# Expert loads placed between the stores of normalised rows, in place of five ahead of the first store

## The chip, the cores and the metric

The kernel runs on one core of one Trainium2 chip. The metric is the device time of one launch in microseconds (us). The engines are TensorE (PE), VectorE (DVE), ScalarE (ACT), GpSimd (POOL) and SyncE (SP), which here only issues transfers. The core's 16 DMA engines move the data.

## What is computed

Four batches of 256 rows of width 512 go through one block: a layer norm modulated by a condition, a masked mixing matrix with an exact gelu and a gated residual, a second modulated layer norm, and a mixture of 32 experts of which every row takes its two best.

```python
mod = (_silu(L0_c) @ L0_wmod).reshape(L0_c.shape[0], 6, 1, -1)
sa, ca, ga, sb, cb, gb = ...
h = _layernorm(x, axis=-1) * (1 + ca) + sa
x = x + ga * _L0_attn_ref(h, w1, w2, b2, sparse_mask)
h = _layernorm(x, axis=-1) * (1 + cb) + sb
logits = xf @ gate_w.T                      # xf: the rows of h, 1024 x 512
w, idx = jax.lax.top_k(logits, 2)
w = jax.nn.softmax(w, axis=-1)
out = sum over experts of combine[:, e, None] * (xf @ W[e].T + b[e])
x = x + gb * out
```

## The kernel before

The 1024 rows are eight tiles of 128 rows, numbered n = 0 to 7. Every engine has a program of its own, written out by hand; engines meet only in semaphores, and an engine that waits holds up all that stands behind it in its own program.

The first stage (0 to 50 us) makes the mixing matrix and the condition's rows. In the second (50 to 104 us) the tiles pass one after another through: `attention(n)` on PE, `gelu(n)` on ACT, `add_attn(n)` on DVE, the second norm's mean and variance (`second_mean`, `squares` on ACT, `second_rstd` on POOL), and `scale_rows(n)` on DVE, which writes the normalised tile into `h2`. From there PE transposes it (`transposes2(n)`, L1211), ACT copies the transpose to `g` (`copy_h2t`, L511), PE makes the 32 gate scores (`logits(n)`, L1218), and DVE picks the two best (`pick(n)`, L750). DVE's program stands in this order: `scale_rows(2)`, `ht_lo_part(3)`, `add_attn(4)`, `pick(0)`, `scale_rows(3)`, `pick(1)`, `add_attn(5)`, ..., `scale_rows(4)`. PE's stands: `attention(4)`, `mod_row(7)`, `transposes2(2)`, `logits(1)`, `attention(5)`, `transposes2(3)`. `transposes2(2)` waits for `pick(0)`, because both use the same bank of `ps_t`.

The tile `h2` has two buffers, used in turn. Each normalised tile is also stored by SP to `h2_rows` in DRAM (`store_h2`, L374), from where the last stage gathers rows per expert. So `scale_rows(n)` for n of 2 and more may overwrite a buffer only when the store of tile n - 2 has landed (the semaphore `h2_written`). It also waits for `rstd2` of its tile (L1033 on POOL).

In the third stage (about 104 to 125 us) the rows' places in the experts' lists are made, and in the fourth (125 to 232 us) the 32 experts follow each other: gather 96 rows, transpose, 24 matmuls of 128x512, scatter. Each expert's weights are 1 MB. They lie in a ring of ten slots: eight in `raw` (slots 0 to 7), two in `bc`. The slots 2 to 7 first hold blocks of `wmod` for the condition (`mod_row`), and `reload(u, job)` waits until PE has used that block (`m_done`) before it loads expert u there. From expert 10 on a load waits until its slot has been split by DVE (`lo_ready`). All the transfers named in this paragraph and the last, but for gathers and scatters, are issued by SP and go through one DMA queue, each spread over the 16 DMA engines.

Ahead of the place that changes SP issues the two condition rows `SB` and `CB` spread over all partitions (L324, two transfers of 256 KB and two of 768 KB) and `load_unit(7)`, 1 MB of `wmod` that `mod_row(7)` needs.

Of the kernel before, what the change touches and what calls it, by code (L numbers as in the profile page):

```python
# [54 lines left out]
GA, SB, CB, GB = range(4)  # L55

ROW_SA, ROW_CA, COL_SA, COL_CA = range(4)
ROW = {GA: 4, SB: 5, CB: 6, GB: 7}
# [13 lines left out]
def adaln_moe(nc, x, w1, w2t, b2, maskt, gatet, wexp, bexp, ct, wmod, consts, out):  # L73
    ctx = ExitStack()
    with ctx:
# [239 lines left out]
        def slot(s):  # L315

            return raw[:, s, :] if s < FIRST else bc[:, (SB, CB)[s - FIRST], :, :].rearrange("p b d -> p (b d)")
# [17 lines left out]
        def _(sp):  # L335
# [32 lines left out]
            def load_expert(e, u):  # L368
                sp.dma_start(slot(u), wexp[bass.ds(e, 1), :, :].rearrange("a p n -> (a p) n")
                             ).then_inc(raw_landed[u], 16)  # L370

            def store_h2(n):
                sp.wait_ge(h2_ready, n + 1)
                sp.dma_start(h2_rows[n * P:(n + 1) * P, :], h2[:, n % 2, :]).then_inc(h2_written[n % 2], 16)  # L374

            def reload(u, job):
                sp.wait_ge(m_done, job + 1)
                load_expert(u, u)
# [9 lines left out]
            load_unit(FIRST - 1)  # L388
            sp.wait_ge(lo_ready, 2 * SPLIT)
            load_expert(0, 0)  # L390
            load_expert(1, 1)
            reload(2, ROW_SA)
            reload(3, ROW_CA)
            reload(4, ROW[GA])
            for n in range(NT):
                store_h2(n)
                if n < 3:
                    u = 5 + n
                    reload(u, {5: ROW[SB], 6: ROW[CB], 7: ROW[GB]}[u])
            for u in range(FIRST, RING):  # L400
                load_expert(u, u)
            with sp.Fori(1, TURNS) as i:
# [1060 lines left out]
```

## Time and profile before

| | |
|---|---|
| median of 3 runs | 267.83 us (267.37 to 268.48) |
| the profiled execution, its own time | 266.66 us |
| its span, first to last instruction | 264.7 us |
| PE busy | 191.0 us (72%) |
| DVE busy | 178.6 us (67%) |
| ACT busy | 146.1 us (55%) |
| POOL busy | 125.0 us (47%) |
| granted clock of PE, mean | 0.845 |
| moved by DMA | 67.08 MB, mean 253 GB/s |

The busy shares are means over stages that have different limits, so they don't tell what a stage waits for. The chain of work that ended last does: it goes back from the last instruction, at each step to what released it. The granted clock of PE has two levels, 1.00 (2.4 GHz) and 0.50 (1.2 GHz).

### The profile page before, as it was taken

What the parts mean: (1) busy time and instruction counts of PE and PEld (TensorE: products, weight loads), DVE (VectorE), ACT (ScalarE), POOL (GpSimd) and SP (SyncE); (2) the same over time, 40 slices, a digit from 0 to 9 for tenths busy, and PEclk for the clock granted to TensorE, in tenths of its full rate; (3) what the DMA queues carried; (4) which work ended last, traced back from release to release, by engine and by line L of the source; (5) the groups of instructions that cost most, each with busy time, mean ns of one, the idle gap of its engine ahead of it and who ended that gap; (6) DMA issues with size and microseconds to landing.
All of it is one profiled execution on the core that took longest, in us unless ns stands there. A gap on an engine that the chain in (4) does not pass through costs nothing.

```text
span 264.7 us, 3532 instructions
## 1 busy us (share of the span) xinstructions
PE 191.0 (72%) x1042; PEld 139.2 (53%) x1042; DVE 178.6 (67%) x277; ACT 146.1 (55%) x228; POOL 125.0 (47%) x131
## 2 busy tenths in 40 slices
PE   0698499098059967774999999999999999940000
PEld 0587477076056746653667767677676776710000
DVE  0827916341271777676479979889898898825993
ACT  3427558518002245311689989899898998602510
POOL 0020542401000313238786878788797572762671
PEclk9999779779856996555899999999999999995555
DMA  5999941699990115507989999999998631029932
GB/s 157 398 400 339 368 155 59 253 417 425 414 373 4 40 40 182 228 2 262 319 280 358 359 341 361 369 352 350 372 366 327 256 132 38 23 70 360 372 136 81
DMA packets 20155, 67.08 MB, mean 253 GB/s; under 512 B 3565, under 2 KB 4077, under 8 KB 15789
## 3 DMA queue, kind: packets, MB, share of 16 engines
q1 hardware_dynamic: 15416, 56.22, 57.4%
q0 software_dynamic: 4400, 9.52, 10.8%
q10 hardware_dynamic: 324, 1.18, 1.4%
q8 instruction: 6, 0.10, 0.1%
q14 instruction: 9, 0.07, 0.1%
HBM read 60.34 MB, written 10.75 MB: 269 GB/s over the span
## 4 chain that ended last, share of the span: by engine, by line
PE 56%; DMA 20%; DVE 12%; issue 6%; ACT 3%; POOL 1%; SPq 1%; POOLq 0%; DVEq 0%; ACTq 0%
PE ps_m L1156 11%; PE ps_m L1154 11%; PE ps_m L1155 11%; DMA h_rows<-h 7%; PE ps_t L1336 4%; PE ps_t L1231 4%; PE ps_t L1218 3%; DMA raw<-y_rows 2%; DMA bc<-mod_rows 2%; PE ps_y L1353 2%; DMA attn_hi<-h_rows,slot_at 2%; DMA raw<-in_w2t 2%; DMA mod_rows<-bc 2%; DVE raw L985 2%; PE ps_y L1154 1%
## 5 line engine op out<-in xcount | busy, mean ns | idle before, releaser
L682 DVE TENSOR_TENSOR w_lo<-raw,w_hi 128x1024 fp32r<-128x1024 f32 x56 | 70.8, 1285 | 13.5 <-ACT w_hi L452 13.4
L452 ACT CAST w_hi<-raw 128x1024 fp32r<-128x1024 f32 x56 | 57.2, 1052 | 6.7 <-DMA raw<-in_w 2.9
L1154 PE MATMUL ps_m<-w_hi,ht_hi 128*96 128x512 f32 x128 | 52.4, 409 | 0.0
L1156 PE MATMUL ps_m<-w_hi,ht_lo 128*96 128x512 f32 x128 | 50.7, 396 | 0.0
L1155 PE MATMUL ps_m<-w_lo,ht_hi 128*96 128x512 f32 x128 | 50.6, 395 | 0.0
L1156 PEld LDWEIGHTS ps_m<-w_hi,ht_lo 128*96 128x96 f32 x128 | 20.9, 163 | 8.9
L1154 PEld LDWEIGHTS ps_m<-w_hi,ht_hi 128*96 128x96 f32 x128 | 21.0, 164 | 6.9
L1155 PEld LDWEIGHTS ps_m<-w_lo,ht_hi 128*96 128x96 f32 x128 | 21.0, 164 | 6.7
L500 ACT ACTIVATE act<-ps_y 128x512 f32<-128x512 f32 x8 | 4.8, 594 | 35.0 <-PE ps_y L1202 35.0
L889 DVE TENSOR_TENSOR ht_lo<-ps_t,ht_hi 128x384 fp32r<-128x384 f32 x32 | 17.6, 551 | 6.9 <-ACT ht_hi L605 4.3
L1211 PE MATMUL ps_t<-cst,h 128*128 128x128 f32 x32 | 6.7, 345 | 21.0 <-DVE top_at L751 14.4
L1067 POOL DMA_INDIRECT attn_hi<-h_rows,slot_at x14 | 17.3, 1233 | 7.5 <-DVE slot_at L865 3.9
L1071 POOL DMA_INDIRECT y_rows<-g,slot_at x14 | 15.8, 1126 | 5.8 <-issue 4.6
L1082 POOL TENSOR_TENSOR xs<-xs,h 128x512 f32<-128x512 f32 x8 | 15.3, 1908 | 5.6 <-DVE h L907 5.5
L605 ACT CAST ht_hi<-ps_t 128x384 fp32r<-128x384 f32 x30 | 14.4, 479 | 5.7 <-PE ps_t L1336 5.7
L1032 POOL TENSOR_SCALAR rstd<-square 128x1 f32<-128x1 f32 x8 | 1.6, 206 | 31.7 <-ACT act L504 31.7
L715 DVE TENSOR_TENSOR act<-act,bc 128x512 f32<-128x512 f32 x8 | 5.5, 687 | 16.5 <-ACT act L500 16.5
L742 DVE SCALAR_TENSOR_TENSOR h<-xs,less_mean,bc 128x512 f32<-128x512 f32 x8 | 6.0, 751 | 15.3 <-DMA h_rows<-h 10.5
L1211 PEld LDWEIGHTS ps_t<-cst,h 128*128 128x128 f32 x32 | 4.3, 170 | 22.5 <-issue 12.4
L1144 POOL TENSOR_TENSOR xs<-xs,raw 128x512 f32<-128x512 f32 x7 | 11.4, 1631 | 9.1 <-DVE raw L988 9.1
L682 DVE TENSOR_TENSOR w_lo<-bc,w_hi 128x1024 fp32r<-128x1024 f32 x12 | 14.3, 1214 | 1.2 <-ACT w_hi L452 1.2
L1067 POOL DMA_INDIRECT attn_lo<-h_rows,slot_at x12 | 12.8, 1070 | 3.7 <-issue 3.7
(156 smaller groups left out, 413.2 us busy)
## 6 DMA issues: line engine op xcount, KB each, us to landing
raw<-in_wexp SPq DMA_DIRECT2D x26, 1024.0 KB, 13.7
raw<-in_wmod SPq DMA_DIRECT2D x6, 1024.0 KB, 13.4
bc<-in_wexp SPq DMA_DIRECT2D x6, 1024.0 KB, 11.0
raw<-y_rows SPq DMA_DIRECT2D x8, 512.0 KB, 7.8
xs<-in_x SPq DMA_DIRECT2D x4, 512.0 KB, 13.6
h_rows<-h SPq DMA_DIRECT2D x8, 256.0 KB, 2.6
out<-xs SPq DMA_DIRECT2D x8, 256.0 KB, 2.3
bc<-mod_rows SPq DMA_DIRECT2D x2, 768.0 KB, 8.8
```

Source lines behind the costliest of these rows:

```text
L452: s.copy(w_hi[:, u % 2, c, :], slot3(slot)[:, c, :]).then_inc(hi_ready, 1)
L605: s.copy(column_part(ht_hi, k), gathered_t(k)).then_inc(xt_hi_done, 1)
L682: d.tensor_tensor(w_lo[:, j % 2, c, :], slot3(slot)[:, c, :], w_hi[:, j % 2, c, :].bitcast(F32), ALU.subtract).then_inc(lo_ready, 1)
L889: d.tensor_tensor(column_part(ht_lo, k), gathered_t(k), column_part(ht_hi, k).bitcast(F32), ALU.subtract).then_inc(xt_lo_done, 1)
L1067: q7.indirect_dma_start(ring_g[s], None, h2_rows, bass.IndirectOffsetOnAxis(ap=at, axis=0), bounds_check=T - 1, oob_is_err=False).then_inc ...
L1071: q7.indirect_dma_start(y_rows, bass.IndirectOffsetOnAxis(ap=at, axis=0), rows, None, bounds_check=K * T - 1, oob_is_err=False).then_inc(d ...
L1082: q7.tensor_tensor(xs[:, n, :], xs[:, n, :], bias_row, ALU.add).then_inc(bias_added, 1)
L1144: q7.tensor_tensor(xs[:, n, :], xs[:, n, :], raw[:, n, 0:D], ALU.add).then_inc(out_ready, 1)
L1154: t_.matmul(out_, l_hi(c), r_hi(c), start=(c == 0), stop=False)
L1155: t_.matmul(out_, l_hi(c), r_lo(c), start=False, stop=False)
L1156: ins = t_.matmul(out_, l_lo(c), r_hi(c), start=False, stop=(c == NC - 1 and not more))
L1211: ins = t_.transpose(ps_t[:, 2 + n % 2, c * P:(c + 1) * P], h2[:, n % 2, c * P:(c + 1) * P], ident)
```

## The change

Before, SP issues the loads of experts 0 to 4 ahead of the store of tile 0, then one load behind each of the stores of tiles 0 to 2. After, only expert 0 stands ahead of the first store; experts 1 and 2 follow it, and one load (experts 3 to 7) follows each of the stores of tiles 1 to 5. The stores of tiles 6 and 7 and the loads of experts 8 and 9 end the row as before. The same transfers are issued, each under the same semaphore conditions.

```diff
             load_unit(FIRST - 1)
             sp.wait_ge(lo_ready, 2 * SPLIT)
             load_expert(0, 0)
-            load_expert(1, 1)
-            reload(2, ROW_SA)
-            reload(3, ROW_CA)
-            reload(4, ROW[GA])
             for n in range(NT):
                 store_h2(n)
-                if n < 3:
-                    u = 5 + n
-                    reload(u, {5: ROW[SB], 6: ROW[CB], 7: ROW[GB]}[u])
+                if n == 0:
+                    load_expert(1, 1)
+                if n < 6:
+                    reload(2 + n, (ROW_SA, ROW_CA, ROW[GA], ROW[SB], ROW[CB], ROW[GB])[n])
             for u in range(FIRST, RING):
                 load_expert(u, u)
```

SP's program of before, from the last block of `wmod` (L339) on; `raw<-in_wexp` is the load of one expert, `h_rows<-h` the store of one normalised tile, and the brackets name the semaphore that an issue waits for:

```order
L339 DMA raw<-in_wmod 128x4x512
L369 DMA raw<-in_wexp 128x2048 [waits lo_ready]
L369 DMA raw<-in_wexp 128x2048
L369 DMA raw<-in_wexp 128x2048 [waits m_done] x3
L374 DMA h_rows<-h 128x512 [waits h2_ready]
L369 DMA raw<-in_wexp 128x2048 [waits m_done]
```

Five loads stand between the last block of `wmod` and the first store. SP's program of the changed kernel at the same place:

```order
L339 DMA raw<-in_wmod 128x4x512
L369 DMA raw<-in_wexp 128x2048 [waits lo_ready]
L374 DMA h_rows<-h 128x512 [waits h2_ready]
L369 DMA raw<-in_wexp 128x2048
L369 DMA raw<-in_wexp 128x2048 [waits m_done]
L374 DMA h_rows<-h 128x512 [waits h2_ready]
L369 DMA raw<-in_wexp 128x2048 [waits m_done]
L374 DMA h_rows<-h 128x512 [waits h2_ready]
```

One load stands ahead of the first store, three ahead of the second and four ahead of the third. The other engines' programs are the same in both kernels.

## Rows read from the trace of the kernel before

**Rows 1.** The page, part 4: the chain that ended last, by line, share of the span.

```profile
PE ps_m L1156 11%; PE ps_m L1154 11%; PE ps_m L1155 11%; DMA h_rows<-h 7%; PE ps_t L1336 4%; PE ps_t L1231 4%; PE ps_t L1218 3%; DMA raw<-y_rows 2%; DMA bc<-mod_rows 2%; PE ps_y L1353 2%; DMA attn_hi<-h_rows,slot_at 2%; DMA raw<-in_w2t 2%; DMA mod_rows<-bc 2%; DVE raw L985 2%; PE ps_y L1154 1%
```

**Rows 2.** That chain in order of time (start, us, what), second stage.

```profile
53.20 17.91 DMA h_rows<-h
71.23 0.76 DVE h L742
```

**Rows 3.** Timeline of SP's issues (start, us, what, count), 46 to 103 us.

```profile
47.41 4.43 SPq L369 DMA_DIRECT2D raw<-in_wexp  x5
...
50.56 1.27 SPq L369 DMA_DIRECT2D raw<-in_wexp  x1
...
53.20 0.33 SPq L374 DMA_DIRECT2D h_rows<-h  x1
...
55.99 0.33 SPq L374 DMA_DIRECT2D h_rows<-h  x1
...
77.16 25.20 SPq L374 DMA_DIRECT2D h_rows<-h  x5
```

**Rows 4.** DMA: issues of 47.4, 50.6, 53.2, 56.0, 89 us; last number: us to landing.

```profile
raw<-in_wexp SPq DMA_DIRECT2D x1, 1024.0 KB, 13.0
...
raw<-in_wexp SPq DMA_DIRECT2D x1, 1024.0 KB, 19.9
...
h_rows<-h SPq DMA_DIRECT2D x1, 256.0 KB, 17.9
...
h_rows<-h SPq DMA_DIRECT2D x1, 256.0 KB, 18.2
...
h_rows<-h SPq DMA_DIRECT2D x1, 256.0 KB, 2.0
```

**Rows 5.** Timeline of DVE, 71 to 77 us; brackets: idle before, and releaser.

```profile
71.23 0.75 DVE L742 SCALAR_TENSOR_TENSOR h<-xs,less_mean,bc 128x512 f32<-128x512 f32 x1 [10.54 <-DMA h_rows<-h]
...
75.46 0.19 DVE L751 FIND_INDEX8 top_at<-top,ps_t 128x8 uint32<-128x32 f32 x1
75.59 0.75 DVE L742 SCALAR_TENSOR_TENSOR h<-xs,less_mean,bc 128x512 f32<-128x512 f32 x1
```

**Rows 6.** Timeline of POOL: the end of `second_rstd(2)`.

```profile
63.74 0.57 POOL L1033 TENSOR_TENSOR rstd<-rstd,half 128x1 f32<-128x1 f32 x1
```

**Rows 7.** Timeline of PE: `transposes2(1)` and `transposes2(2)`.

```profile
59.46 0.60 PE L1211 MATMUL ps_t<-cst,h 128*128 128x128 f32 x4
...
75.80 1.08 PE L1211 MATMUL ps_t<-cst,h 128*128 128x128 f32 x4 [10.61 <-DVE top_at L751]
```

**Rows 8.** Timeline of ACT: `gelu(4)`, `gelu(5)` and `gelu(6)`.

```profile
64.21 0.60 ACT L500 ACTIVATE act<-ps_y 128x512 f32<-128x512 f32 x1 [0.82 <-PE ps_y L1202]
...
84.24 0.60 ACT L500 ACTIVATE act<-ps_y 128x512 f32<-128x512 f32 x1 [18.09 <-PE ps_y L1202]
...
89.72 0.60 ACT L500 ACTIVATE act<-ps_y 128x512 f32<-128x512 f32 x1 [3.70 <-PE ps_y L1202]
```

**Rows 9.** Stretches: length, busy PE, PEld, DVE, ACT, POOL; granted clock, DMA share, GB/s.

```profile
46.70:49.50 2.80, 0.00 (x0) 0.00 (x0) 1.12 (x1) 2.13 (x5) 2.09 (x5) 1.00 0.42 118
50.00:53.20 3.20, 0.00 (x0) 0.00 (x0) 1.53 (x3) 0.64 (x2) 0.76 (x2) 0.50 0.94 389
53.20:56.40 3.20, 3.17 (x10) 2.69 (x11) 2.69 (x5) 0.00 (x0) 0.66 (x1) 0.50 1.03 405
56.60:65.00 8.40, 8.40 (x73) 6.48 (x71) 1.39 (x3) 5.51 (x11) 0.96 (x3) 1.00 1.02 423
...
65.20:70.00 4.80, 0.00 (x0) 0.00 (x0) 0.00 (x0) 0.95 (x4) 0.75 (x2) 1.00 1.00 408
...
75.80:83.50 7.70, 7.70 (x24) 6.22 (x24) 1.76 (x5) 0.00 (x0) 0.00 (x0) 0.50 0.39 160
...
101.00:125.00 24.00, 15.85 (x75) 13.54 (x73) 17.64 (x54) 7.13 (x10) 9.83 (x9) 0.50 0.50 178
...
128.50:200.00 71.50, 71.50 (x355) 49.32 (x354) 63.72 (x67) 62.81 (x90) 57.44 (x47) 1.00 0.99 348
```

## The prediction, before the changed kernel had run

> **What bounds the kernel now.** I read the page's chain that ended last before anything else. It is mostly matmuls of the experts' stage, but one item in it is neither arithmetic nor a weight: 7% of the span is the store of a normalised tile to DRAM [rows 1]. In the chain by time that is a single store, 17.91 us from 53.20, and the DVE instruction that it releases at 71.23 [rows 2]. On DVE that instruction is the first half of `scale_rows(2)`, and DVE stood idle for 10.54 us before it [rows 5], so DVE had been ready since 60.7. It needs the buffer of `h2` that tile 0's store still reads.
>
> Why the store takes 17.9 us is seen in SP's issues and their landings. A store issued into an empty queue lands in 2.0 us [rows 4]. This one was issued behind five expert loads, the first at 47.41, the last at 50.56 [rows 3]. Those two landed 13.0 and 19.9 us after their issue [rows 4], which is at 60.4 and 70.5. So four loads of 1 MB took 10.1 us, 2.5 us each, and the store landed at 53.2 + 17.9 = 71.1, 0.6 us behind the last of them. The second store tells the same: issued at 55.99 behind one more load [rows 3], it landed 18.2 us later [rows 4], at 74.2, which is 71.1 + 2.5 + 0.6. The queue thus lands its transfers in the order of issue, at 2.5 us for 1 MB and 0.6 us for a tile, and the DMA engines were busy all of that time (share 1.00 at 408 GB/s) [rows 9].
>
> While DVE waits, PE waits too: idle 10.61 us before `transposes2(2)` [rows 7]. In that pause its clock fell from 1.00 to 0.50, and it stayed at 0.50 for the whole of the next stretch of 7.70 us, in which PE was busy all the time [rows 9]. That is a second price of the same wait.
>
> **The change, part by part.**
>
> *Loads of experts 1 to 4 leave the place ahead of the first store.* What stands ahead of it is then the load of expert 0 alone, landing at 60.4 as now, since nothing ahead of that load is altered. The store lands at 60.4 + 0.6 = 61.0. `scale_rows(2)` is then held by something else: its variance. `second_rstd(2)` on POOL ends at 63.74 + 0.57 = 64.31 [rows 6]; nothing on the way to it waits for a store. DVE starts at about 64.3 in place of 71.23: **6.9 us** earlier. The store has 3.3 us to spare. From there DVE's program is the same to the end of `pick(0)`, at 75.65 before [rows 5], and PE's `transposes2(2)`, which waits for that, moves from 75.80 to 68.9.
>
> *PE's clock in the tile that follows.* PE now pauses from 65.2 to 68.9, 3.7 us in place of 10.6. `transposes2`, `logits` and `attention` of one tile, up to the gelu that reads the result, took from 59.46 to 64.21 at level 1.00, that is 4.75 us, and from 75.80 to 84.24 at level 0.50, 8.44 us [rows 7, 8]. So up to 3.7 us more are to be had. In the earlier pause that began at 46.7 the level was 1.00 for 2.8 us and 0.50 after 3.3 us; in the later one it was still 1.00 after 4.8 us [rows 9]. A pause of 3.7 us lies between, and either may come. If the clock falls and comes back as it did after the first pause, where PE worked 3.20 us at 0.50 before it had 1.00 again [rows 9], half of those 3.2 us is lost, and 3.7 - 1.6 = 2.1 us is the gain. The bounds are 0 (low throughout, as now) and 3.7; I take **2.5 us**, nearest to the case of the short pause, with some weight for a clock that doesn't fall at all.
>
> *Three loads ahead of the second store, four ahead of the third.* In the queue's order: expert 1 at 63.5, expert 2 at 66.0, the second store at 66.6. `scale_rows(3)` needs it; it stood at 75.59 right behind `pick(0)` [rows 5], so now at 68.7: 2.1 us to spare. Expert 3 then lands at 69.1 and the third store at 69.7, needed by `scale_rows(4)`, which comes behind `gelu(5)`, now at 84.24 - 9.4 = 74.8 at the earliest [rows 8]. The later stores each have one load in front of them, so at most 3.1 us where they had 2.0, and two tiles' time before their buffer is wanted: 2 x 5.48 us, by the spacing of `gelu(5)` and `gelu(6)` [rows 8]. I price these at nothing.
>
> *Loads that move back.* Each load also waits now for the store ahead of it to be issued. The last, expert 7, comes behind the store of tile 5. The stores end by 77.16 + 25.20 = 102.4 before [rows 3] and some 9 us sooner after, and the experts' stage starts at 125 before and at about 116 after. So even expert 7 has over 20 us more than its 2.5, and experts 8 and 9, which are issued behind the last store in both kernels, have what they had. Without that cover each late load would cost up to 2.5 us. `reload` also waits until PE has used the block; the last of them, for `mod_row(7)`, is used when PE falls idle at 65.2 [rows 9], long before its load is due, so that adds no wait. SP has nothing else to do in between.
>
> *Is the gain kept to the end?* From 75.8 on every stage hangs on the one before it through DVE's, PE's and SP's programs, none of which changes, and the experts' stage is bound by PE, busy 71.50 of 71.50 us [rows 9]. An earlier start moves it whole. What may differ is the clock between 101 and 125, where PE is busy 15.85 us at level 0.50 [rows 9]: one stretch as long as that of 3.2 us at the other level there is worth 1.6 us, either way. I enter 0 and keep 1.6 for the range.
>
> **The sum.** 6.9 + 2.5 = 9.4 us. The profiled execution took 266.66 us with a span of 264.7, so it would take 257.3 and span 255.3. The median of the runs, 267.83, lies 1.2 us above that execution, and I forecast it: 267.83 - 9.4 = **258.4 us**.
>
> **A rule weighed.** The four transfers issued from 47.41 to 55.99 landed in the order of their issue, at 60.4, 70.5, 71.1 and 74.2 [rows 3, 4]. The Trainium skill, "DMA: Bandwidth & Descriptors", section "Two DMAs through the same engine are not ordered", says that descriptors of one queue of one engine start in order but are pipelined, and that nothing orders transfers across the 16 engines. By that alone a store's landing needn't follow from its place in the queue, and the time would be 267.8, the third rival below; the trace has the stores at 0.6 us behind the load ahead of them both times.
>
> **The rivals.**
>
> 1. *The clock doesn't fall in the short pause.* Then the whole 3.7 us come back: 267.8 - 6.9 - 3.7 = 257.2, and 255.6 if the stretch from 101 to 125 gains its 1.6 too. For it: level 1.00 still after 4.8 us without a matmul. Against: 0.50 after 3.3 us in the first pause [rows 9].
>
> 2. *Another store takes the place of the one removed.* If loads and stores in turn flow at half the rate seen (5 us a load), the second store lands at 61.0 + 10 + 1.2 = 72.2 instead of 66.6, so `scale_rows(3)` starts 3.5 us late, and the time is at most 258.4 + 3.5 = 261.9; slower still, and a third store joins it. Against: the two stores among loads cost only their own 0.6 us.
>
> 3. *The place in the queue doesn't matter*, because a store's data or its completion is held up by something else in that stretch. Then nothing moves: 267.8. Against: both landings fit the sum of bytes ahead.
>
> 4. *Slower: every store is late.* Four tiles (4 to 7) wait for a store that now has a load in front. It decides from the point where a load and a store together take more than the 5.5 us between tiles plus a quarter of the gain, 5.5 + 9.4 / 4 = 7.9 us, against 3.1 us by the rows. At 9 us the price is 4 x 3.5 = 14, and the time 267.8 - 9.4 + 14 = 272.4.
>
> **How the numbers follow.** Forecast (257.5 to 260.5) 0.55; rival 1 (255 to 257.5) 0.22; rival 2 (260.5 to 266.4) 0.15; rival 3 0.05; rival 4 0.03. The range of 255.0 to 262.0 takes in the forecast with the clock's bounds (267.8 - 6.9 - 0 = 260.9 at its upper end), rival 1 and the near half of rival 2, about 0.84. A measurement of this kernel can tell a difference of about 0.5%, 1.3 us, from none. Faster by more than that: 0.55 + 0.22 + 0.15 = 0.92; within it 0.05; slower 0.03.
>
> **What would show it.** In the profile of the changed kernel the chain should have no store of 17.9 us. DVE's idle time ahead of `scale_rows(2)` should be about 3.6 us, ended by POOL's L1033, not by `h_rows`; the first store should land about 8 us after its issue, the second 10 to 11. PE's pause before `transposes2(2)` should be about 3.7 us, and the gelu that follows come 5 to 6.3 us after that transpose where it came 8.44. The experts' stage should start some 9 us earlier and take as long as before. The prediction is wrong if a store still ends DVE's wait, if PE stays at 0.50 through the whole next tile, or if the pause only moves to a later tile.

## The result, and the profile after

| | before | changed | ratio, 95% interval |
|---|---|---|---|
| median | 267.6 us (4 runs, 265.93 to 268.48) | 260.36 us (4 runs, 259.8 to 261.16) | 0.9739 [0.9684, 0.9794] |
| profiled execution, its span | 266.66, 264.7 us | 260.41, 258.6 us | |

The change makes the kernel 7.2 us faster. (Ratios leave out the few runs in a slower state of the chip; medians are of all runs.) The forecast was 9.4 us, and a time of 258.4 within 255.0 to 262.0. In the page's chain that ended last the store of a tile, 7% before [rows 1], is gone:

```profile
PE ps_m L1151 12%; PE ps_m L1153 12%; PE ps_m L1152 12%; PE ps_t L1228 5%; PE ps_t L1333 5%; PE ps_t L1215 3%; DMA raw<-y_rows 3%; DMA raw<-in_w2t 3%; PE ps_y L1350 2%; DMA attn_hi<-h_rows,slot_at 2%; DMA bc<-mod_rows 2%; DVE raw L982 2%; DMA mod_rows<-bc 2%; PE ps_y L1151 2%; PE ps_y L1152 2%
```

(The changed kernel's loop is three lines shorter, so what is L1033 in the kernel before is L1030 here.) The issues of SP in the changed kernel (start, us): expert 0, and the stores of tiles 0, 1 and 2.

```profile
48.05 1.66 SPq L369 DMA_DIRECT2D raw<-in_wexp  x1
...
53.40 0.32 SPq L374 DMA_DIRECT2D h_rows<-h  x1
...
56.19 0.33 SPq L374 DMA_DIRECT2D h_rows<-h  x1
...
66.81 0.33 SPq L374 DMA_DIRECT2D h_rows<-h  x1
```

The same four in the view of DMA issues; the last number is the time from issue to landing.

```profile
raw<-in_wexp SPq DMA_DIRECT2D x1, 1024.0 KB, 12.5
...
h_rows<-h SPq DMA_DIRECT2D x1, 256.0 KB, 7.9
...
h_rows<-h SPq DMA_DIRECT2D x1, 256.0 KB, 10.6
...
h_rows<-h SPq DMA_DIRECT2D x1, 256.0 KB, 3.5
```

Expert 0 lands at 60.6 and the first store at 61.3, where it landed at 71.1 [rows 3, 4]; the second at 66.8, the third at 70.3. Now the engines that waited, from the timeline of the changed kernel: `second_rstd(2)` on POOL, `scale_rows(2)` on DVE, `gelu(5)` on ACT, `transposes2(2)` on PE.

```profile
64.63 0.57 POOL L1030 TENSOR_TENSOR rstd<-rstd,half 128x1 f32<-128x1 f32 x1
...
65.24 0.75 DVE L739 SCALAR_TENSOR_TENSOR h<-xs,less_mean,bc 128x512 f32<-128x512 f32 x1 [3.67 <-POOL rstd L1030]
...
77.12 0.60 ACT L497 ACTIVATE act<-ps_y 128x512 f32<-128x512 f32 x1 [10.07 <-PE ps_y L1199]
...
69.81 1.09 PE L1208 MATMUL ps_t<-cst,h 128*128 128x128 f32 x4 [3.73 <-DVE top_at L748]
```

DVE waits 3.67 us where it waited 10.54, and for the variance, not the store [rows 5]. `scale_rows(2)` starts 71.23 - 65.24 = 6.0 us sooner, `transposes2(2)` 75.80 - 69.81 = 6.0 us, and `gelu(5)` 84.24 - 77.12 = 7.1 us [rows 5, 7, 8]. Last, stretches of the changed kernel, in the columns of [rows 9] (the third number from the end is the granted clock):

```profile
53.40:58.00 4.60, 4.57 (x13) 3.80 (x14) 2.69 (x5) 0.00 (x0) 0.66 (x1) 0.50 1.05 415
...
66.10:68.20 2.10, 0.00 (x0) 0.00 (x0) 2.10 (x3) 0.94 (x4) 1.15 (x2) 1.00 0.97 390
68.50:69.80 1.30, 0.00 (x0) 0.02 (x1) 1.23 (x7) 0.00 (x0) 0.66 (x2) 0.50 0.49 129
69.80:75.20 5.40, 5.39 (x19) 4.82 (x20) 1.79 (x5) 0.00 (x0) 0.00 (x0) 0.50 0.91 347
75.50:90.00 14.50, 12.78 (x67) 9.30 (x66) 8.75 (x23) 5.45 (x13) 2.13 (x7) 1.00 0.48 158
92.50:118.00 25.50, 16.62 (x77) 14.35 (x78) 18.96 (x58) 7.60 (x11) 10.69 (x10) 0.50 0.48 167
118.50:122.90 4.40, 4.40 (x13) 2.90 (x13) 0.87 (x2) 1.52 (x2) 3.48 (x4) 0.50 0.92 309
123.30:195.00 71.70, 71.70 (x356) 49.48 (x355) 64.19 (x68) 62.93 (x91) 56.24 (x45) 1.00 0.98 349
```

PE's clock fell in the short pause too, between 68.2 and 68.5, and came back some 5.5 us into the next tile. At the start of the experts' stage PE works 4.40 us at 0.50. The row of before that answers to this one is

```profile
125.60:128.00 2.40, 2.40 (x8) 1.65 (x7) 0.56 (x1) 0.48 (x1) 1.79 (x3) 0.50 0.90 347
```

So the two traces part like this: 6.0 us from the store, 1.1 from the clock in tile 2, 0 in between (the first 512-column matmul of the experts' stage at 118.52 against 125.60, 7.1 us sooner), and 1.0 lost again where the experts start with 4.4 in place of 2.4 us of half pace. That makes 6.1, the difference of the spans. The last of these is scatter between executions as far as the traces tell: in those of the experiments the half pace there lasted 2.3 to 5.2 us. The medians differ by 7.2, since the profiled execution of before lies about 1 us below its median and that of the changed kernel on its own.

### The profile page after: what moved, and what is told of

The parts are those of the page before. It is cut to its first block, busy times and chain, and to the rows that moved or that the text cites. A ratio compares the mean times of both kernels' runs of the same rounds, so it can differ in the third digit from the quotient of the medians.

```text
span 258.6 us, 3532 instructions
## 1 busy us (share of the span) xinstructions
PE 191.2 (74%) x1042; PEld 139.5 (54%) x1042; DVE 178.5 (69%) x277; ACT 145.9 (56%) x228; POOL 124.8 (48%) x131
## 4 chain that ended last, share of the span: by engine, by line
PE 60%; DMA 13%; DVE 12%; issue 6%; ACT 5%; POOL 2%; SPq 1%; POOLq 0%; DVEq 0%; ACTq 0%
PE ps_m L1151 12%; PE ps_m L1153 12%; PE ps_m L1152 12%; PE ps_t L1228 5%; PE ps_t L1333 5%; PE ps_t L1215 3%; DMA raw<-y_rows 3%; DMA raw<-in_w2t 3%; PE ps_y L1350 2%; DMA attn_hi<-h_rows,slot_at 2%; DMA bc<-mod_rows 2%; DVE raw L982 2%; DMA mod_rows<-bc 2%; PE ps_y L1151 2%; PE ps_y L1152 2%
## 5 line engine op out<-in xcount | busy, mean ns | idle before, releaser
L1068 POOL DMA_INDIRECT y_rows<-g,slot_at x14 | 14.3, 1025 | 7.6 <-issue 4.4
L1029 POOL TENSOR_SCALAR rstd<-square 128x1 f32<-128x1 f32 x8 | 2.4, 306 | 31.3 <-ACT act L501 31.2
L1068 POOL DMA_INDIRECT y_rows<-y_more,slot_at x9 | 11.1, 1230 | 7.3 <-ACT y_more L607 5.4
L1017 POOL TENSOR_SCALAR rstd<-mv 128x2 f32<-128x2 f32 x4 | 2.0, 507 | 25.6 <-DVE mv L688 25.6
## 6 DMA issues: line engine op xcount, KB each, us to landing
h_rows<-h SPq DMA_DIRECT2D x8, 256.0 KB, 2.8
out<-xs SPq DMA_DIRECT2D x8, 256.0 KB, 2.3
```

The lines of the kernel that those rows point to most:

```text
L1068: q7.indirect_dma_start(y_rows, bass.IndirectOffsetOnAxis(ap=at, axis=0), rows, None, bounds_check=K * T - 1, oob_is_err=False).then_inc(d ...
```

## The experiments

The theory: the first store lands behind what stands ahead of it in SP's queue, 2.5 us for each load, and this costs time only from the point where the variance of tile 2 is ready; behind the wait comes PE's clock as a second price. All ratios are against runs of the kernel before made with them.

**How many loads may stand ahead.** One more than in the change:

```diff
             load_expert(0, 0)
+            load_expert(1, 1)
             for n in range(NT):
                 store_h2(n)
-                if n == 0:
-                    load_expert(1, 1)
```

> The changed kernel with one more load, of expert 1, put back ahead of the first store. Theory (the store's place in the queue counts only until the variance of tile 2 is ready): in the changed kernel the first store landed at 61.3 us and the variance was ready at 65.2. One load more adds 2.5 us, so the store lands at 63.8, still before 65.2, and DVE's wait before the second norm of tile 2 is again ended by POOL's L1030. Time as the changed kernel, 260.4 within 1 us. Rival (each load ahead of the store costs its 2.5 us): 262.9.

Measured: 260.02 us, ratio 0.9753 [0.9706, 0.9800]. The trace is of the slowest of its five runs, 262.03. The store was issued at 53.22 and landed 10.3 us later, at 63.5. DVE's row, and the stretch from `transposes2(2)` on:

```profile
64.42 0.75 DVE L738 SCALAR_TENSOR_TENSOR h<-xs,less_mean,bc 128x512 f32<-128x512 f32 x1 [3.66 <-POOL rstd L1029]
```

```profile
69.00:77.00 8.00, 8.00 (x25) 6.38 (x25) 1.76 (x5) 0.00 (x0) 0.00 (x0) 0.50 0.74 284
```

DVE still waits for POOL, so the load costs nothing, as the theory has it; the rival's 2.5 us don't appear in the median. In this trace the whole next tile ran at 0.50.

Four ahead (experts 0 to 3):

```diff
             load_expert(0, 0)
+            load_expert(1, 1)
+            reload(2, ROW_SA)
+            reload(3, ROW_CA)
             for n in range(NT):
                 store_h2(n)
-                if n == 0:
-                    load_expert(1, 1)
-                if n < 6:
+                if 2 <= n < 6:
```

> The changed kernel with the loads of experts 1, 2 and 3 put back ahead of the first store. Theory: the store lands at 61.3 + 3 x 2.5 = 68.8 us, 3.6 us after the variance of tile 2, and it ends DVE's wait again. Tile 2 starts 3.6 us later than in the changed kernel, and PE's pause grows from 3.7 to 7.3 us, so that the next tile of PE takes up to 8.4 us where it took 7.3: 260.4 + 3.6 + 0 to 1.1 = 264.0 to 265.1. Rival (only the order of loads and stores counts, not how many loads are ahead): as before, 267.6, or as the changed kernel, 260.4.

Measured: 264.66 us, ratio 0.9924 [0.9889, 0.9959]. The store was issued at 52.70 and landed after 15.7 us, at 68.4, and DVE waits for it:

```profile
68.51 0.75 DVE L740 SCALAR_TENSOR_TENSOR h<-xs,less_mean,bc 128x512 f32<-128x512 f32 x1 [7.87 <-DMA h_rows<-h]
```

The time lies inside the range that the theory gave, and both rivals' times, 267.6 and 260.4, lie outside its interval. Two, four and five loads ahead gave 260.0, 264.7 and 267.0 in runs made together, and one load 260.4: nothing from one to two, 4.6 us more for the next two loads, 2.3 for the fifth. Three were not tried.

**A late second store.** Six loads between the first and the second store:

```diff
                 if n == 0:
                     load_expert(1, 1)
-                if n < 6:
-                    reload(2 + n, (ROW_SA, ROW_CA, ROW[GA], ROW[SB], ROW[CB], ROW[GB])[n])
+                    for u, job in zip(range(2, 7), (ROW_SA, ROW_CA, ROW[GA], ROW[SB], ROW[CB])):
+                        reload(u, job)
+                if n == 1:
+                    reload(7, ROW[GB])
```

> The changed kernel with experts 1 to 6 all loaded right behind the first store, ahead of the second, and expert 7 behind the second. It measures what a late second store costs. The second store is issued at 56.2 us behind six loads: it lands at 61.3 + 6 x 2.5 + 0.6 = 76.9 us where it landed at 66.8. The second norm of tile 3 then starts at 77 in place of 69.6. Theory (that norm has slack until PE wants its transpose at 77.0): the transpose moves to 77 + 1.6 = 78.6, and the time is 260.4 + 1.6 = 262.0. Rival (no slack, the store's lateness counts whole): 260.4 + 7.4 = 267.8.

Measured: 263.27 us, ratio 0.9855 [0.9820, 0.9890]. By the two ratios that is 0.0116, about 3.1 us, over the changed kernel, with an error of about 1.7. The timeline has DVE's `scale_rows(3)` waiting for the store, issued at 56.91 and 20.5 us under way, and PE's `transposes2(3)` behind it:

```profile
77.49 0.75 DVE L741 SCALAR_TENSOR_TENSOR h<-xs,less_mean,bc 128x512 f32<-128x512 f32 x1 [7.53 <-DMA h_rows<-h]
...
79.59 1.09 PE L1210 MATMUL ps_t<-cst,h 128*128 128x128 f32 x4 [2.19 <-DVE top_at L750]
```

So 7.5 us of DVE's wait become 2.2 of PE's: the slack is there, and the rival's 267.8 is out. The price looks like more than the 1.6 us expected, though the error just allows that. In the trace the clock fell again in that pause of 2.2 us and stayed at 0.50 until 85.8:

```profile
77.45:79.00 1.55, 0.00 (x0) 0.00 (x0) 1.47 (x3) 1.55 (x3) 0.00 (x0) 1.00 0.69 278
79.25:79.55 0.30, 0.00 (x0) 0.00 (x0) 0.30 (x3) 0.00 (x0) 0.19 (x1) 0.50 0.13 48
79.60:85.70 6.10, 6.10 (x21) 5.33 (x22) 4.00 (x13) 0.00 (x0) 1.07 (x2) 0.50 0.23 87
```

So another tile ran at half pace, 7.7 us from `transposes2(3)` to its gelu where the changed kernel took 5.6. Here the pause cost about as much again as its length.

**The same loads, the store on another queue.** The kernel before, with the first store issued by ACT:

```diff
             for n in range(NT):
-                store_h2(n)
+                if n == 0:
+                    sp.wait_ge(h2_ready, 1)
+                else:
+                    store_h2(n)
...
             squares(1)
+            a.wait_ge(h2_ready, 1)
+            a.dma_start(h2_rows[0:P, :], h2[:, 0, :]).then_inc(h2_written[0], 16)
             gelu(3)
```

> The kernel before with one edit: the first store is issued by ACT on its own queue, behind its squares of tile 1, in place of SP's queue; SP's five loads stay ahead, and SP still waits for the tile before it issues expert 5. Theory (a transfer waits for what stands ahead in its own queue): the store shares the DMA engines with one load at a time and lands 1 to 4 us after its issue at 53.4, so the variance of tile 2 ends DVE's wait, and the time is that of the changed kernel, 260.4 within 1.5 us. Rival (it waits because the DMA engines are full with loads, whatever the queue): it lands at about 71 and the time is 267.6.

Measured: 260.25 us, ratio 0.9789 [0.9727, 0.9851], the same as the changed kernel within what the intervals can tell, with all five loads still ahead in SP's queue. From its view of DMA issues, expert 0 (issued by SP at 47.44) and the store (by ACT at 53.15), and from its timeline `scale_rows(2)`:

```profile
raw<-in_wexp SPq DMA_DIRECT2D x1, 1024.0 KB, 13.5
...
h_rows<-h ACTq DMA_DIRECT2D x1, 256.0 KB, 8.0
```

```profile
64.61 0.75 DVE L747 SCALAR_TENSOR_TENSOR h<-xs,less_mean,bc 128x512 f32<-128x512 f32 x1 [3.66 <-POOL rstd L1038]
```

What costs is the place in the queue, not the amount of loads in flight. The second store, which stays in SP's queue behind six loads here, still holds DVE up:

```profile
74.35 0.75 DVE L747 SCALAR_TENSOR_TENSOR h<-xs,less_mean,bc 128x512 f32<-128x512 f32 x1 [5.31 <-DMA h_rows<-h]
```

PE waits only 0.20 us for that, which again is the slack of the second store.

One figure missed: the store took 8.0 us, not 1 to 4. It landed at 61.2, 0.3 us after expert 0, which had been issued 5.7 us ahead of it on the other queue, and ahead of experts 1 to 4. The Trainium skill, "DMA: Bandwidth & Descriptors", section "Queues, rings and completion order", says that the write which raises a transfer's semaphore lands only after every earlier write of the same DMA engine, across its queues.
**The clock alone.** The changed kernel with PE's pause filled by matmuls whose result nobody reads:

```diff
             mod_row(7, ROW[GB])
+            pe.wait_ge(m_read, ROW[CB] + 1)
+            for _ in range(16):
+                t_.matmul(ps_m[:, 0, :], attn_hi[:, 0, 0:P], attn_hi[:, 0, :], start=True, stop=True)
             transposes2(2)
```

> The changed kernel with 16 matmuls of 128x512 added on PE behind mod_row(7), in the pause of 3.7 us before the transposes of tile 2; their result is read by nobody. It measures the clock term alone. In the changed kernel's trace that pause took the clock to 0.50, and the tile from its transpose to its gelu took 7.3 us; with the level at 1.00 it took 4.75 (rows of before). Theory: PE stays at 1.00, the gelu comes 2.6 us sooner, and the time is 260.4 - 2.6 = 257.8. Rival (the added work only delays the transposes, or the clock doesn't follow PE's pauses): 260.4 or a little more.

Measured: 256.98 us, ratio 0.9618 [0.9565, 0.9670], 3.4 us below the changed kernel. Its stretches, the pause and the tile behind it:

```profile
66.00:69.90 3.90, 3.90 (x24) 2.94 (x17) 3.79 (x10) 1.15 (x4) 2.10 (x3) 1.00 0.81 286
69.90:74.60 4.70, 4.70 (x27) 3.67 (x26) 1.80 (x5) 0.00 (x0) 0.00 (x0) 1.00 0.93 322
```

`transposes2(2)` comes at 69.92 as without the matmuls, and `gelu(5)` at 74.67, after 4.75 us where it was 7.31. The gain is 0.8 us above the 2.6 expected, within what the intervals can tell. The same fill, 46 matmuls in the pause of 10.6 us of the kernel before (`range(46)` in the diff above):

> The kernel before, five loads ahead of the first store as they were, with 46 matmuls of 128x512 added on PE behind mod_row(7), in its pause of 10.6 us; their result is read by nobody. It parts the two prices of the wait: DVE still waits for the store until 71, but PE's clock stays at 1.00. Theory: the transposes of tile 2 stay at 75.8, and the tile from there to its gelu takes 4.75 us where it took 8.44: 267.3 - 3.7 = 263.6. The move of the loads and the clock together are then worth 6.9 + 3.7 in full, which the changed kernel with its pause filled has shown (257.0). Rival (the clock's price is smaller than the rows of before say, or the matmuls slow the transfers): 266 to 268.

Measured: 264.86 us, ratio 0.9911 [0.9871, 0.9951]. From its timeline:

```profile
71.97 0.75 DVE L742 SCALAR_TENSOR_TENSOR h<-xs,less_mean,bc 128x512 f32<-128x512 f32 x1 [10.03 <-DMA h_rows<-h]
...
81.65 0.60 ACT L500 ACTIVATE act<-ps_y 128x512 f32<-128x512 f32 x1 [14.27 <-PE ps_y L1202]
```

DVE's wait is about what it was, and the tile takes 4.7 us, from the transposes at 76.93 to 81.65, where it took 8.44. But only 2.2 of these 3.7 us arrive in the median. This profiled execution, 266.76 us, lies near the upper end of its runs (263.56 to 267.07) and shows where they can go. Its `transposes2(1)` comes at 60.71, 1.2 us later than before, although its program up to there is the same. PE waits 1.3 us longer for a gather (this run, then before):

```profile
124.19 0.90 PE L1339 MATMUL ps_t<-cst,attn_hi 96*128 96x96 f32 x4 [4.67 <-DMA attn_hi<-h_rows,slot_at]
...
124.99 0.90 PE L1336 MATMUL ps_t<-cst,attn_hi 96*128 96x96 f32 x4 [3.40 <-DMA attn_hi<-h_rows,slot_at]
```

And the clock rose at 130.0, 5.2 us after the experts' first 512-column matmul, where before it was 2.6. How much of this the other runs share isn't settled.

With both pauses filled the two kernels differ by 264.86 - 256.98 = 7.9 us; by the ratios, 0.9911 - 0.9618 = 0.029, with an error of about 0.007 from their intervals, 6 to 10 us. That is the price of the wait itself, as far as the fill leaves all else alone. Without the fill they differ by 7.2. So no gain from the clock can be told from none in the medians; the two traces show 1.1 us. Within an error of about 2 us the short pause costs what the long one did.

**What is last once the store is out of the way.** The squares of tile 2 earlier on ACT:

```diff
             squares(1)
+            squares(2)
             gelu(3)
             copy_h2t(0)
             modulate(3)
             pair_cast(3)
-            squares(2)
```

> The changed kernel with ACT's squares of tile 2 ahead of the gelu of tile 3, where they stood behind the cast of pair 3. Nothing is added or left out. It asks what holds the second norm of tile 2 once the store is out of the way. Theory: it is the variance, ready at 65.2 us because ACT's squares stand late; early, they are ready near 57, and then the store (61.3) and DVE's own add of tile 3 (61.6) are last. The norm starts at 61.6 in place of 65.2, the pick of tile 0 still waits for the add of tile 4, whose gelu comes at 65.1, and ends near 68: the transposes of tile 2 come at 68.0 in place of 69.8. 260.4 - 1.8 = 258.6, and up to 2.6 less, 256.0, if the shorter pause of 2 us leaves PE's clock at 1.00. Rival (the store still holds it): 260.4.

Measured: 256.12 us, ratio 0.9578 [0.9538, 0.9617]. PE's row in its timeline:

```profile
69.04 0.63 PE L1208 MATMUL ps_t<-cst,h 128*128 128x128 f32 x4 [1.64 <-DVE top_at L748]
```

`scale_rows(2)` starts at 62.85, right behind DVE's own work. The pause shrank to 1.64 us, and in it the clock stayed at 1.00:

```profile
67.40:69.00 1.60, 0.01 (x1) 0.00 (x0) 1.43 (x6) 0.97 (x4) 0.62 (x2) 1.00 1.04 426
```

`gelu(5)` comes at 73.80, 4.8 us after the transposes, and the time is at the lower end of what was expected, 256.0. With DVE's pick of tile 0 moved up as well:

```diff
             scale_rows(2)
+            pick(0)
             ht_lo_part(3)
             add_attn(4)
-            pick(0)
             scale_rows(3)
```

> As the kernel before it in this list, and DVE's pick of tile 0 moved ahead of the low part of pair 3 and the add of tile 4. Theory: the transposes of tile 2 then follow mod_row(7) at 66 with no pause to speak of, PE's clock stays at 1.00, and the gelu of tile 5 comes near 70.8 in place of 77.1: 260.4 - 6.3 = 254.1. Rival (the pause reappears one step later, behind the add of tile 4 or the second store, landing at 66.8): 256 to 258.

Measured: 253.63 us, ratio 0.9496 [0.9459, 0.9534]. From its timeline:

```profile
66.63 0.66 PE L1208 MATMUL ps_t<-cst,h 128*128 128x128 f32 x4
```

No pause is left ahead of the transposes, and `gelu(5)` comes at 71.41, 5.7 us sooner than in the changed kernel. This version beats both kernels without any added work. Filling PE's pause before tile 0's transposes on top of it (the same three lines with `range(29)`, between `attention(2)` and `transposes2(0)`):

> The kernel with the early variance and the early pick, and 29 matmuls of 128x512 added in PE's pause of 7 us before the transposes of tile 0; their result is read by nobody. Theory: the stretch from those transposes to the gelu of tile 3 takes 3.9 us where it took 6.3, so what follows comes 2.4 us sooner: 253.6 - 2.4 = 251.2. The first store, landing at 61.3, is then the last thing that the second norm of tile 2 waits for, since DVE would be ready near 59.7, but PE is busy until mod_row(7) is done near 63.7, so that this wait costs nothing. Rival (the store's wait costs its 1.6 us after all): 252.8. A transposes that start late behind the added matmuls would give 253.6 or more.

Measured: 252.39 us, ratio 0.9469 [0.9394, 0.9544]. From its timeline:

```profile
61.03 0.75 DVE L739 SCALAR_TENSOR_TENSOR h<-xs,less_mean,bc 128x512 f32<-128x512 f32 x1 [1.69 <-DMA h_rows<-h]
...
66.77 0.75 DVE L739 SCALAR_TENSOR_TENSOR h<-xs,less_mean,bc 128x512 f32<-128x512 f32 x1 [1.30 <-DMA h_rows<-h]
```

`gelu(3)` comes at 57.29, 3.8 us after tile 0's transposes, and the level is 1.00 from 36 to 84 us. Both stores end DVE's waits again, the second one too, which had not been foreseen; PE then waits 0.36 us at the next transposes. The median lies between the two expectations and 1.2 us below the version without the fill, about what the intervals can tell apart.

## Why the prediction was right, and where it was not

- **What bounds the kernel.** Right: the store's place in one queue, and nothing about the store itself (four loads against five, and the store on another queue).
- **The queue's arithmetic.** Forecast landings were 61.0, 66.6 and 69.7 for the first three stores; they were 61.3, 66.8 and 70.3.
- **What is late next.** Right: the variance of tile 2. The 6.9 us were 6.0 in this trace, because POOL's result came at 65.2 in place of 64.3. The start of the tile before had 4.57 us at 0.50 where the trace of before had 3.17 [rows 9]. That is no effect of the change, but scatter: the kernel before with its pause filled has the late `transposes2(1)` too, at 60.71, and the kernel with two loads ahead has it at 59.53. In the traces of the experiments with the same wait, `scale_rows(2)` starts at 64.4 to 65.5. By the medians with filled pauses the term is 7.9, with 6.9 well within its error.
- **The step that failed: "PE's clock in the tile that follows", 2.5 us.** The gelu was to come 5 to 6.3 us after the transposes; it came after 7.31. The sign and the bounds, 0 and 3.7, held, the value did not: the trace has 8.44 - 7.31 = 1.1. Of the kernels below, the first four have the same pause of 3.7 us, the last two a shorter one or none:

| kernel | pause, us | `transposes2(2)` to `gelu(5)`, us |
|---|---|---|
| changed | 3.73 | 7.31 |
| two loads ahead | 3.74 | 8.51 |
| burst | 3.72 | 7.33 |
| store by ACT | 3.77 | 7.09 |
| early variance | 1.64 | 4.76 |
| pause filled | 0 | 4.75 |

  The clock fell in all four, so the case in which it doesn't fall, to which rival 1 gave 0.22, did not come. And when it had fallen, PE worked 5.0 to 8.2 us before it rose (5.5 in the changed kernel), not the 3.2 seen after the first pause [rows 9]. That 3.2 was one draw, and the shortest. Behind the first pause PE does the same work in ten of the eleven kernels here, and the level rose 3.3 to 5.2 us after the first transpose there, 4.8 in the changed kernel. The row of the early variance with the early pick, the longest:

```profile
53.90:59.00 5.10, 5.10 (x14) 4.17 (x15) 2.61 (x5) 0.81 (x2) 1.42 (x3) 0.50 1.03 410
```

  What PE does behind the two pauses differs too: one tile's transposes and then the 512-column matmuls of `attention` behind the first, behind the second also the 32-column gate scores ahead of them. That this adds to the time is argued, not shown. The pause being a third as long said nothing of its price.
- **Kept to the end.** The stages in between moved whole. In these two traces 1.0 us went at the start of the experts, within the 1.6 kept for the range, which had been argued from the stage ahead of it.
- **Loads that move back, later stores.** Priced at nothing, and nothing was seen: from the third store on, each landed in 3.5 us or less and none ended a wait of DVE.
- **The sum.** 2.2 us too large by the medians. With the pauses filled they put the wait at 7.9 and so leave the clock's 2.5 as what failed, within an error of about 2 us. The two traces put 1.4 of their shortfall of 3.3 there, 0.9 in the first term and 1.0 at the experts' start. The range held; the time, 260.36, lies at the upper edge of the forecast's own band, 257.5 to 260.5.

## What to carry to other kernels

A small store that a later step waits for belongs ahead of bulk prefetches in its queue, or on another queue; only as many loads may stand ahead as land before the next thing that this step waits for, here two. Once a wait is gone, look at once for what is next in the same place: two moved steps there were worth nearly as much again (253.6 against 260.4 us). And don't scale a clock's price with the pause: unless a trace shows that the level stays up, count the half pace of the work behind the pause in full, and don't size it from a single earlier stretch.

## What the runs showed that was not expected

- A pause of PE of 3.7 us took the clock down in four traces of four, one of 2.2 us did so once, one of 1.64 us did not. The length alone doesn't decide: in the seven pauses ahead of `transposes2(2)` and `transposes2(3)` in which the level fell, it did so between 1.6 us (the pause of 2.2) and 5.0 us (the kernel before) after PE had stopped.
- The level stayed at 0.50 through the 25.50 us from 92.50 to 118.00 in the changed kernel, in which PE was busy 16.62 us with transposes and narrow matmuls.
- 16 matmuls whose result nobody reads, in a pause of 3.7 us, gave 3.4 us.
- A 256 KB store alone on its queue took 8.0 us to land beside loads on another queue, against 2.0 us with nothing in flight [rows 4].
